# A fused two-layer transformer block: the five step lists that its engines walk, drawn anew

**Profiler page.** One profiled execution on the slowest core, in us unless ns is written; L12 is line 12 of the kernel. 1 busy time (PEld: TensorE's weight loads), 2 busy tenths in 40 slices (PEclk: granted clock), 3 DMA queues, 4 the chain that ended last, 5 costly groups with the idle time before them and its releaser, 6 DMA issues.

```text
span 236.6 us, 4944 instructions
## 1 busy us (share of the span) xinstructions
PE 226.2 (96%) x1776; PEld 174.6 (74%) x1776; DVE 174.2 (74%) x366; ACT 156.9 (66%) x323; POOL 116.6 (49%) x202
## 2 busy tenths in 40 slices
PE   6999999999999999999999999999999989999994
PEld 2689574675666668558679999999996866767673
DVE  3689798998986996999483876478756859585543
ACT  2421783674999889675897838769228876877930
POOL 7237638259106505953549211767636877782000
PEclk9997999999999999999999999999999999999999
DMA  6980000005000000005300000000000000000112
GB/s 214 326 320 3 1 0 4 1 0 200 30 0 8 0 4 6 3 0 195 123 4 0 3 0 1 3 0 3 0 1 3 0 1 0 3 1 7 41 44 94
DMA packets 3642, 9.76 MB, mean 41 GB/s; under 512 B 536, under 2 KB 920, under 8 KB 3360
## 3 DMA queue, kind: packets, MB, share of 16 engines
q1 hardware_dynamic: 3616, 9.41, 11.1%
HBM read 8.23 MB, written 1.05 MB: 39 GB/s over the span
## 4 chain that ended last, share of the span: by engine, by line
PE 73%; POOL 9%; DVE 7%; ACT 4%; issue 4%; POOLq 1%; ACTq 0%; DVEq 0%
PE ring L864 13%; PE ring L858 11%; PE ring L859 10%; PE ring L860 10%; PE psx L997 7%; PE pv L967 5%; PE ring L921 5%; PE ring L1167 3%; DVE nm L1248 3%; PE psx L947 3%; POOL qn L553 2%; PE pv L1156 2%; POOL rn L500 2%; POOL nt L499 1%; PE ring L871 1%
## 5 line engine op out<-in xcount | busy, mean ns | idle before, releaser
L1248 DVE TENSOR_REDUCE nm<-ring 128x2 f32<-128x512 f32 x64 | 40.2, 684 | 3.4 <-PE ring L921 2.6
L643 ACT ACTIVATE ps<-psx 128x1024 f32<-128x1024 f32 x32 | 31.2, 1024 | 6.1 <-PE psx L947 6.0
L858 PE MATMUL ring<-wqkv_hi,xm_hi 128*128 128x512 f32 (+1 forms) x64 | 24.3, 380 | 0.1
L497 POOL TENSOR_TENSOR nt<-ss,rn 128x64 f32<-128x64 f32 (+1 forms) x24 | 7.4, 310 | 30.4 <-DVE rn L1212 29.2
L859 PE MATMUL ring<-wqkv_lo,xm_hi 128*128 128x512 f32 (+1 forms) x64 | 22.3, 348 | 0.0
L860 PE MATMUL ring<-wqkv_hi,xm_lo 128*128 128x512 f32 (+1 forms) x64 | 22.2, 347 | 0.0
L997 PE MATMUL psx<-ident_b 128*128 128x512 bf16 x66 | 19.5, 415 | 2.0 <-POOL ones L479 2.0
L921 PE MATMUL ring<-kstk,qstk 64*128 64x256 f32 x128 | 18.3, 323 | 1.6 <-DVE nm L1248 1.4
L921 PEld LDWEIGHTS ring<-kstk,qstk 64*128 64x128 f32 x128 | 11.7, 184 | 10.5 <-DVE nm L1248 6.2
L858 PE MATMUL ring<-xm_hi,w_sb 128*128 128x256 f32 x64 | 18.6, 291 | 0.1
L860 PE MATMUL ring<-xm_hi,w_sb 128*128 128x256 f32 x64 | 18.1, 283 | 0.0
(11 more groups left out here) (193 smaller groups left out, 660.9 us busy)
## 6 DMA issues: line engine op xcount, KB each, us to landing
stage_a<-in_wada SPq DMA_DIRECT2D x3, 512.0 KB, 7.8
xs<-in_x SPq DMA_DIRECT2D x4, 256.0 KB, 6.8
stage_a<-in_wfc SPq DMA_DIRECT2D x1, 1024.0 KB, 5.0
stage_b<-in_wfc SPq DMA_DIRECT2D x1, 1024.0 KB, 7.4
out<-x SPq DMA_DIRECT2D x4, 256.0 KB, 2.1
stage_b<-in_wqkv SPq DMA_DIRECT2D x1, 768.0 KB, 5.3
stage_a<-in_wqkv SPq DMA_DIRECT2D x1, 768.0 KB, 4.3
row<-in_rows SPq DMA_DIRECT2D x1, 394.0 KB, 7.1
```

Source lines behind the costliest of these rows:

```text
L643: a.activation(ps[:, n % 4], psx[:, n % 2], ACT.Exp).then_inc(exp_done, 1)
L858: mm(dst, lhs[0], rhs[0], start=start, stop=False)
L1248: v.tensor_reduce(nm[:, :, par, p], bank(key).rearrange("p (q n) -> p q n", q=TB), AX.X, ALU.max, negate=True).then_inc(ring_dve, 1)
```

**Timings so far.**

| what | value |
|---|---|
| device time, median of 3 runs | 239.0 us (238.54 to 239.06) |
| span of the profiled execution, first to last instruction | 236.6 us |
| TensorE matmuls busy (PE) | 226.2 us, 96% |
| VectorE busy (DVE) | 174.2 us, 74% |
| ScalarE busy (ACT) | 156.9 us, 66% |
| GpSimd busy (POOL) | 116.6 us, 49% |
| fill matmuls (L997), 66 of them | 19.5 us busy |
| chain that ended last, by engine | PE 73%, POOL 9%, DVE 7%, ACT 4%, issue 4% |

**Reference program.**

```python
# layer 0; ada = silu(cond) @ Wada.T + bada, in six parts
qkv = (ln(x) * (scale1 + 1) + shift1) @ Wqkv.T + qkv_bias
qn, kn = q / norm(q) * sm, k / norm(k)
p = softmax(qn @ kn.T + attn_bias)
x = x + ((p @ v) @ Wproj.T + bproj) * gamma1
h = gelu((ln(x) * (scale2 + 1) + shift2) @ Wfc1.T + bfc1)
x = x + (h @ Wfc2.T + bfc2) * gamma2
# layer 1
qkv = rms_norm(x, cond @ norm_w.T + 1) @ qkv_w.T
q, k = rope(unit(q) * sqrt(scale)), rope(unit(k) * sqrt(scale))
p = softmax(where(mask, q @ k.T, -1e30))
x = x + (p @ v) @ out_w.T
```

**Patch.** The lists of all five engines are put in another order. The steps in them are the same ones, among them all 33 `busy` steps. The diff, cut to the parts of TensorE's, VectorE's and GpSimd's lists that matter here, and the list of the transfers:

```diff
@@ -82,79 +82,79 @@
 SYNC_ORDER = steps("""
-shift0:0 load_w1 load_wout1 shift0:1 shift0:2 shift0:3 load_wqkv1 load_w2 proj1:0 proj1:1 proj1:2 proj1:3
+load_w1 shift0:0 shift0:1 shift0:2 shift0:3 load_wout1 load_w2 load_wqkv1 proj1:0 proj1:1 proj1:2 proj1:3
 """)
...
 TENSOR_ORDER = steps("""
-busy:0 busy:1 busy:2 busy:3 busy:4 busy:5 ada busy:6 normed0:0 busy:7 busy:8 busy:9 busy:10 busy:11 busy:12
-busy:13 qk0:0.0 busy:14 qk0:0.1 normed0:1 ada_rest busy:15 v0:0 v0:1 normed0:2 busy:16 qk0:1.0 qk0:1.1 busy:17
-flag gamma_rows turnq0:0.0 busy:18 turnk0:0.0 branch turnq0:0.1 turnk0:0.1 busy:32 gamma:0 max0:0.0 busy:24
-max0:0.1 busy:25 max0:0.2 gamma:1 busy:26 normed0:3 max0:0.3 busy:27 max0:0.4 busy:28 busy:29 max0:0.5 qk0:2.0
-qk0:2.1 max0:0.6 busy:30 turnq0:1.0 turnq0:1.1 busy:31 max0:0.7 busy:19 turnk0:1.0 busy:20 turnk0:1.1 shift0:0
-gamma:2 max0:1.0 busy:21 busy:22 max0:1.1 busy:23 max0:1.2 score0:0.0 score0:0.1 qk0:3.0 score0:0.2 max0:1.3
-value0:0.0 score0:0.3 max0:1.4 score0:0.4 qk0:3.1 score0:0.5 max0:1.5 value0:0.1 max0:1.6 score0:0.6 score0:0.7
-max0:1.7 value0:0.2 out0:0.0 turnq0:2.0 value0:0.3 shift0:1 turnk0:2.0 turnq0:2.1 gamma:3 turnk0:2.1 out0:0.1
...
-normed1:0 heads0:2 score0:3.0 score0:3.1 v0:3 score0:3.2 score0:3.3 value0:3.0 score0:3.4 score0:3.5 value0:3.1
-normed1:1 proj0:2 score0:3.6 score0:3.7 out0:3.0 fc1:0.0 value0:3.2 value0:3.3 fc1:0.1 fc1:0.2 fc1:0.3 out0:3.1
-fc1:1.0 heads0:3 fc1:1.1 fc1:1.2 proj0:3 normed1:2 fc2:0 normed1:3 fc1:1.3 fc1:2.0 fc1:2.1 fc1:2.2 fc1:2.3
-normed2:0 fc2:1 qk1:0.0 qk1:0.1 fc1:3.0 fc1:3.1 fc1:3.2 fc1:3.3 normed2:1 fc2:2 turn1:0.0 fc2:3 normed2:2 v1:0
-turn1:0.1 qk1:1.0 qk1:1.1 score1:0.0 score1:0.1 normed2:3 v1:1 qk1:2.0 qk1:2.1 v1:2 turn1:1.0 turn1:1.1
-turnp1:0.0 score1:1.0 turnp1:0.1 score1:1.1 turninv1:0 qk1:3.0 value1:0 turn1:2.0 qk1:3.1 turn1:2.1 v1:3
-turnp1:1.0 score1:2.0 turnp1:1.1 score1:2.1 value1:1 turnp1:2.0 turn1:3.0 turn1:3.1 turninv1:1 proj1:0
-score1:3.0 turnp1:2.1 score1:3.1 turninv1:2 value1:2 turnp1:3.0 turnp1:3.1 proj1:1 value1:3 turninv1:3 proj1:2
-proj1:3
-""")
...
-VECTOR_ORDER = steps("""
-silu stats0:0 norm0:0 ada split_wqkv0:0 split_wqkv0:1 split0:0 stats0:1 head_scales qk0:0.0 norm0:1 stats0:2
-qk0:0.1 sums0:0 split0:1 norm0:2 ada_rest v0:0 stats0:3 v0:1 bias_count qk0:1.0 lo0:0.0 qk0:1.1 lo0:0.1 flag
-gamma_rows sums0:1 norm0:3 split0:2 max0:0.0 max0:0.1 max0:0.2 max0:0.3 max0:0.4 lo0:1.0 max0:0.5 lo0:1.1
...
+busy:0 busy:1 busy:2 busy:3 busy:4 busy:5 busy:6 ada busy:7 normed0:0 busy:8 busy:9 busy:10 busy:11 busy:12
+busy:13 busy:14 busy:15 qk0:0.0 qk0:0.1 normed0:1 busy:16 v0:0 busy:17 busy:18 ada_rest flag gamma_rows busy:19
+normed0:2 qk0:1.0 qk0:1.1 busy:20 branch gamma:0 gamma:1 v0:1 turnk0:0.0 turnk0:0.1 turnq0:0.0 turnq0:0.1
+busy:21 normed0:3 max0:0.0 busy:22 max0:0.1 busy:23 max0:0.2 busy:24 busy:25 max0:0.3 qk0:2.0 max0:0.4 busy:26
+busy:27 max0:0.5 busy:28 busy:29 max0:0.6 qk0:2.1 turnk0:1.0 max0:0.7 busy:30 turnk0:1.1 shift0:0 turnq0:1.0
+turnq0:1.1 busy:31 gamma:2 max0:1.0 busy:32 score0:0.0 max0:1.1 score0:0.1 max0:1.2 score0:0.2 score0:0.3
+max0:1.3 value0:0.0 max0:1.4 score0:0.4 qk0:3.0 max0:1.5 score0:0.5 value0:0.1 max0:1.6 qk0:3.1 score0:0.6
+max0:1.7 score0:0.7 turnq0:2.0 value0:0.2 shift0:1 gamma:3 turnk0:2.0 turnk0:2.1 turnq0:2.1 out0:0.0 score0:1.0
...
+proj0:1 heads0:2 normed1:0 score0:3.0 score0:3.1 v0:3 score0:3.2 score0:3.3 proj0:2 value0:3.0 score0:3.4
+score0:3.5 value0:3.1 normed1:1 score0:3.6 score0:3.7 fc1:0.0 out0:3.0 value0:3.2 value0:3.3 fc1:0.1 fc1:0.2
+fc1:0.3 fc1:1.0 out0:3.1 fc1:1.1 heads0:3 fc1:1.2 fc1:1.3 proj0:3 normed1:2 fc2:0 fc1:2.0 fc1:2.1 fc1:2.2
+normed1:3 fc1:2.3 fc2:1 normed2:0 fc1:3.0 fc1:3.1 fc1:3.2 qk1:0.0 fc1:3.3 qk1:0.1 fc2:2 normed2:1 fc2:3
+turn1:0.0 qk1:1.0 turn1:0.1 qk1:1.1 normed2:2 score1:0.0 v1:0 score1:0.1 v1:1 v1:2 qk1:2.0 qk1:2.1 turn1:1.0
+turn1:1.1 turnp1:0.0 score1:1.0 turnp1:0.1 normed2:3 score1:1.1 value1:0 turninv1:0 qk1:3.0 qk1:3.1 turn1:2.0
+turn1:2.1 v1:3 turnp1:1.0 score1:2.0 proj1:0 turnp1:1.1 score1:2.1 turn1:3.0 turninv1:1 turn1:3.1 turnp1:2.0
+score1:3.0 value1:1 turninv1:2 score1:3.1 turnp1:2.1 turnp1:3.0 value1:2 turnp1:3.1 proj1:1 turninv1:3 value1:3
 proj1:2 proj1:3
 """)
...
+VECTOR_ORDER = steps("""
+silu stats0:0 norm0:0 ada stats0:1 split_wqkv0:0 split0:0 split_wqkv0:1 norm0:1 head_scales stats0:2 qk0:0.0
+qk0:0.1 sums0:0 v0:0 bias_count norm0:2 split0:1 ada_rest flag gamma_rows stats0:3 qk0:1.0 qk0:1.1 lo0:0.0
+lo0:0.1 v0:1 norm0:3 split0:2 sums0:1 max0:0.0 max0:0.1 max0:0.2 max0:0.3 qk0:2.0 max0:0.4 max0:0.5 lo0:1.0
...
 POOL_ORDER = steps("""
-const_sel const_v stats0:0 stats0:1 stats0:2 const_stack root0:0 unit0:0.0 unit0:0.1 stats0:3 root0:1 xbias0:0
...
+const_stack const_sel stats0:0 stats0:1 key_scales stats0:2 const_v root0:0 unit0:0.0 unit0:0.1 mask stats0:3
...
```

More of the change, by code:

```diff
@@ L97 @@
[L97 to L101, removed]
@@ new lines @@
+max0:1.7 score0:0.7 turnq0:2.0 value0:0.2 shift0:1 gamma:3 turnk0:2.0 turnk0:2.1 turnq0:2.1 out0:0.0 score0:1.0
+max0:2.0 value0:0.3 max0:2.1 score0:1.1 score0:1.2 max0:2.2 score0:1.3 max0:2.3 score0:1.4 out0:0.1 score0:1.5
+max0:2.4 value0:1.0 max0:2.5 value0:1.1 max0:2.6 heads0:0 value0:1.2 max0:2.7 score0:1.6 score0:1.7 turnk0:3.0
+turnq0:3.0 shift0:2 proj0:0 turnq0:3.1 turnk0:3.1 out0:1.0 score0:2.0 score0:2.1 max0:3.0 value0:1.3 max0:3.1
+v0:2 max0:3.2 score0:2.2 score0:2.3 max0:3.3 out0:1.1 score0:2.4 score0:2.5 max0:3.4 value0:2.0 max0:3.5
@@ new lines @@
+value0:2.1 max0:3.6 score0:2.6 score0:2.7 max0:3.7 heads0:1 value0:2.2 value0:2.3 shift0:3 out0:2.0 out0:2.1
+proj0:1 heads0:2 normed1:0 score0:3.0 score0:3.1 v0:3 score0:3.2 score0:3.3 proj0:2 value0:3.0 score0:3.4
+score0:3.5 value0:3.1 normed1:1 score0:3.6 score0:3.7 fc1:0.0 out0:3.0 value0:3.2 value0:3.3 fc1:0.1 fc1:0.2
+fc1:0.3 fc1:1.0 out0:3.1 fc1:1.1 heads0:3 fc1:1.2 fc1:1.3 proj0:3 normed1:2 fc2:0 fc1:2.0 fc1:2.1 fc1:2.2
+normed1:3 fc1:2.3 fc2:1 normed2:0 fc1:3.0 fc1:3.1 fc1:3.2 qk1:0.0 fc1:3.3 qk1:0.1 fc2:2 normed2:1 fc2:3
@@ L111 @@
+turn1:0.0 qk1:1.0 turn1:0.1 qk1:1.1 normed2:2 score1:0.0 v1:0 score1:0.1 v1:1 v1:2 qk1:2.0 qk1:2.1 turn1:1.0
+turn1:1.1 turnp1:0.0 score1:1.0 turnp1:0.1 normed2:3 score1:1.1 value1:0 turninv1:0 qk1:3.0 qk1:3.1 turn1:2.0
+turn1:2.1 v1:3 turnp1:1.0 score1:2.0 proj1:0 turnp1:1.1 score1:2.1 turn1:3.0 turninv1:1 turn1:3.1 turnp1:2.0
+score1:3.0 value1:1 turninv1:2 score1:3.1 turnp1:2.1 turnp1:3.0 value1:2 turnp1:3.1 proj1:1 turninv1:3 value1:3
+proj1:2 proj1:3
 """)
 VECTOR_ORDER = steps("""
-silu stats0:0 norm0:0 ada split_wqkv0:0 split_wqkv0:1 split0:0 stats0:1 head_scales qk0:0.0 norm0:1 stats0:2
@@ L115 @@
-qk0:0.1 sums0:0 split0:1 norm0:2 ada_rest v0:0 stats0:3 v0:1 bias_count qk0:1.0 lo0:0.0 qk0:1.1 lo0:0.1 flag
-gamma_rows sums0:1 norm0:3 split0:2 max0:0.0 max0:0.1 max0:0.2 max0:0.3 max0:0.4 lo0:1.0 max0:0.5 lo0:1.1
-qk0:2.0 qk0:2.1 max0:0.6 sums0:2 max0:0.7 neg0:0 split0:3 shift0:0 split_wproj max0:1.0 max0:1.1 max0:1.2
-qk0:3.0 max0:1.3 lo0:2.0 max0:1.4 qk0:3.1 max0:1.5 max0:1.6 max0:1.7 lo0:2.1 out0:0.0 neg0:1 shift0:1 sums0:3
-out0:0.1 max0:2.0 max0:2.1 max0:2.2 max0:2.3 max0:2.4 lo0:3.0 max0:2.5 v0:2 max0:2.6 max0:2.7 neg0:2 heads0:0
@@ new lines @@
+qk0:0.1 sums0:0 v0:0 bias_count norm0:2 split0:1 ada_rest flag gamma_rows stats0:3 qk0:1.0 qk0:1.1 lo0:0.0
+lo0:0.1 v0:1 norm0:3 split0:2 sums0:1 max0:0.0 max0:0.1 max0:0.2 max0:0.3 qk0:2.0 max0:0.4 max0:0.5 lo0:1.0
+max0:0.6 qk0:2.1 lo0:1.1 max0:0.7 neg0:0 shift0:0 split0:3 sums0:2 max0:1.0 max0:1.1 max0:1.2 max0:1.3
+split_wproj max0:1.4 qk0:3.0 max0:1.5 lo0:2.0 max0:1.6 qk0:3.1 max0:1.7 neg0:1 lo0:2.1 shift0:1 sums0:3 out0:0.0
+max0:2.0 max0:2.1 max0:2.2 max0:2.3 out0:0.1 max0:2.4 max0:2.5 lo0:3.0 max0:2.6 heads0:0 max0:2.7 neg0:2
@@ new lines @@
+shift0:2 lo0:3.1 proj0:0 stats1:0 out0:1.0 max0:3.0 max0:3.1 v0:2 max0:3.2 max0:3.3 out0:1.1 max0:3.4 max0:3.5
+max0:3.6 max0:3.7 neg0:3 norm1:0 heads0:1 shift0:3 out0:2.0 out0:2.1 proj0:1 heads0:2 stats1:1 v0:3 split1:0
+norm1:1 proj0:2 out0:3.0 split1:1 stats1:2 gelu:0.0 out0:3.1 gelu:0.1 gelu:0.2 heads0:3 gelu:0.3 norm1:2
+gelu:1.0 proj0:3 stats1:3 gelu:1.1 split1:2 gelu:1.2 gelu:1.3 norm1:3 fc2:0 gelu:2.0 gelu:2.1 split1:3 gelu:2.2
+norm2:0 fc2:1 split2:0 gelu:2.3 gelu:3.0 gelu:3.1 gelu:3.2 norm2:1 rsums1:0 rope:0.0 gelu:3.3 rope:0.1 split2:1
@@ L130 @@
+fc2:2 fc2:3 norm2:2 rsums1:1 max1:0.0 split2:2 max1:0.1 rope:1.0 rope:1.1 inv1:0.0 norm2:3 inv1:0.1 turnp1:0.0
+rsums1:2 max1:1.0 turnp1:0.1 split2:3 rope:2.0 rope:2.1 heads1_scaled:0 max1:1.1 inv1:1.0 rsums1:3 rope:3.0
+turnp1:1.0 max1:2.0 rope:3.1 inv1:1.1 proj1:0 inv1:2.0 turnp1:1.1 max1:2.1 inv1:2.1 max1:3.0 turnp1:2.0
+heads1_scaled:1 max1:3.1 turnp1:2.1 turnp1:3.0 inv1:3.0 heads1_scaled:2 inv1:3.1 turnp1:3.1 proj1:1
+heads1_scaled:3 proj1:2 proj1:3
 """)
 SCALAR_ORDER = steps("""
-silu split_wqkv0:0 split_wqkv0:1 normed0:0 square0:0.0 head_scales square0:0.1 normed0:1 normed0:2 hi0:0.0
@@ L134 @@
[L134 to L148, removed]
@@ L149 @@
```

(28 more changed lines are left out.)

**Effect.** New time over old: 1.0183, so slower.

The new lists make the kernel slower: 242.61 us median (242.3 to 243.62, 4 runs) against 238.77 us (237.87 to 239.06, 4 runs) for the kernel before. The ratio is 1.0183, 95% interval 1.0152 to 1.0214.

The account below looks back on a forecast made before the run. TensorE was taken to bound the kernel, busy for 226.2 of 236.6 us. Gains of 0.8, 0.2 and 1.0 us made 239.0 less 2.0, 237.0 us, range 234.6 to 239.9.

Parts of the forecast that it names:

- can only take from: Whole kernel: no instruction goes, so the new lists can only reduce TensorE's 10.4 us outside its busy time.
- 0.8 us for the row maxima: Layer 0's attention: scores or values set between neighbouring `max0` steps shorten TensorE's holds by VectorE's row maxima, gaining 0.8 us.
- 0.2 us for the next stage: Stage after layer 0's row maxima: `heads0:2` and `proj0:2` come earlier, gaining 0.2 us.
- Layer 1: 1.0 us was predicted: Layer 1: `qk1:1.0` goes ahead of `normed2:2` and `v1:0`, batch 1's loop starts about 2 us earlier, gaining 1.0 us.
- "The change leaves both" ends: Head before the first matmul and tail of last residual and store: some 5 us idle together, left by the change.
- The named way to a slower kernel: Layer 0's start: VectorE's earlier steps delay first turns and maxima 3 us, not won back: 240.3 us; slower by over 0.2%: 0.22.
- the work that was moved ahead: Start: gammas, `normed0:3` and two fills precede the first `max0`, delaying it by about what they take; about even.

**Why the prediction was wrong.**

**The main cause, which the prediction did not have.** It forecast 237.0 us, faster than before; the new lists took 242.61 us. It held that the new lists "can only take from" TensorE's 10.4 us of idle time, and gave a term to each stage that had some. The MLP had only 0.15 us of it and so got no term. That step failed: a stage without idle time can get some, and this one cost 4.4 us more than before. GpSimd's list now starts the split of the layer-1 weights about 9 us earlier (140.05 for 149.26 us): it stands ahead of `stats2:0`, a step on the first MLP output, and the old list has it behind. VectorE at that time still has two gelu subtractions and a normalisation to do before it empties the first MLP output. In that stretch GpSimd and VectorE took turns, three GpSimd pieces of 1.33 to 1.74 us and VectorE subtractions of 1.78 us each for 0.68; the bank came free 3.2 us later than without the overlap, TensorE sat idle for 1.8 us, and then its clock stood at 1.2 GHz instead of 2.4 for some 3.4 us. With nothing changed but this split set one step later in GpSimd's list, the kernel took 239.29 us for 242.61: 3.3 of the 3.8 us lost. The split then ran beside VectorE operations that TensorE does not wait for.

The Trainium skill, "SBUF — State Buffer", section "Who interferes with whom", says that a VectorE instruction with two inputs in SBUF contends with a GpSimd instruction that reads SBUF, and that the one that starts second waits until the first has ended. This case's trace agrees: both VectorE subtractions ended 0.55 us behind the end of the GpSimd piece that was under way. Applied to the two lists, the rule would have put this rival into the prediction.

**Of the 3.3 us, idle time and clock.** With four more fill steps set into the idle time the clock stayed at full and the kernel took 241.6 us, 1.0 us less; the 1.7 us that the low clock cost in the records came back only in part, since ScalarE's gelu then held TensorE.

**The order on VectorE** decides who waits. With the first MLP output emptied ahead of the two gelu steps, and the overlap kept, the kernel took 241.13 us, and TensorE waited 1.3 us for the normalisation behind them. So the late bank took both: the split running there, and a VectorE list that has three steps ahead of the emptying.

**Layer 0's attention: 0.8 us for the row maxima and 0.2 us for the next stage were predicted; 0.1 to 0.7 us were gained.** The profiled executions show 1.1 us, the last transposed score at 117.8 for 118.9 us, but part of that is the clock: TensorE was at half clock for 3.4 us near the start of the kernel before, and not in the new one. In an execution with the new order up to there and such a stretch, that score started at 118.8 us, a gain of 0.1 us. An estimate from the other side: of the kernel before, the six executions with a mean clock of 0.993, which one such stretch gives, took 238.78 us in the median, and the twelve with 0.999 or more 238.36 us; 0.4 us off the 1.1 leave 0.7. The mechanism of the 0.8 us was right: the matmuls' wait for the row maxima fell from 1.4 to 0.6 us. The sum was not, as new waits took part of it back: with the stretch on both sides, TensorE's idle time up to that score is 4.7 for 5.15 us. That the profiles' 1.1 us lie so near the predicted 1.0 is luck.

**Layer 1: 1.0 us was predicted, 0.6 us measured.** The loop of batch 1 does start earlier behind the last MLP output: ScalarE's first copy comes 2.4 us behind it (181.22 less 178.8), before 3.7 (179.21 less 175.5). But its `unit1` pair ends 12.5 us after that start, before 11.6: VectorE now does a split between the two row maxima ahead of its rotary steps, which start 3.3 us behind its steps on the row sums, 2.2 before, and GpSimd's second `unit1` waited 0.36 us for the last of them. From the last MLP output to the last `unit1` it is 37.5 us for 38.7, and 0.6 of those 1.2 us are given back behind it (19.8 for 19.2 us to the last residual).

**"The change leaves both" ends: not the tail.** From the start of the last residual to the end of the span it is 4.7 us, 3.2 before, because 8 of the 128 packets of the last store come 1.5 us late. With GpSimd's split moved behind the first MLP output the last residual starts 0.9 us earlier than in the profile of the kernel before, a lead that its half clock near the start may account for, and the kernel is 0.46% slower all the same; its tail is 5.1 us. Another 0.9 us stay in the MLP, with the split moved or not: TensorE waits ahead of the last output's matmuls (`fc2:3`). In the new kernel VectorE's last gelu subtraction, which now has a normalisation, the row sums and a rotary step right ahead of it, ends at 172.65 us, 0.14 us before TensorE goes on; that it is what TensorE waits for was not tested by itself. The cause of the late packets is open: a packet of the instruction queue moves at that moment in all five traces of the new order and not in that of the old one, but with the branch of TensorE's list moved to its old place it still fell into the store (wait for the store 3.0 us).

**The named way to a slower kernel** was late first turns and maxima, as VectorE does `gamma_rows` and `stats0:3` ahead of `lo0:0.0` (240.3 us). Its sign came true for another reason. `stats0:3` stands ahead of `lo0:0.0` in the old list too. The first row maximum is late, by 1.1 us in the profiles and by 2.0 us with the half clock on both sides. TensorE is busy for 2.0 us more up to it (35.12 for 33.08 us), which fits the work that was moved ahead, as the prediction had it. VectorE did not keep the stage late: the 2.0 us are won back by the last transposed score.

**What to carry to other kernels.**

When lists are redrawn, look at the stages that have no idle time as hard as at those that have: compare the long GpSimd steps with what VectorE does at the same time, and follow each bank or buffer that VectorE gives back there. Here the profile showed such a loss as a longer busy time of the same shape (1.78 for 0.68 us), with no wait on either engine, so compare the shortest and the longest duration of a form. An idle time of TensorE in a dense stage can cost more than itself: here the clock fell behind one of 1.8 us, though not behind one of 1.3 us. Before two profiles are compared mark by mark, compare their granted clocks; here a stretch at half clock near the start of one made up part of a gain.

**What was not expected of the hardware.**

Three GpSimd subtractions of 128x512 float32 and VectorE's operations alternated strictly for 4.7 us, one each in turn. A VectorE operation with one input, `norm1:3`, was held too: its first half took 1.36 us, and both halves 1.69 us for 0.73. One that reads a PSUM bank and one input in SBUF was not: with the first MLP output emptied ahead of the gelu steps, that operation started at 142.18 us, beside a GpSimd piece from 141.69 to 142.99 us, and took its usual 0.69 us.

An idle time of 1.8 us, behind dense matmuls at the full clock, was followed by 3.4 us at the half clock; one of 1.3 us, with the first MLP output emptied first, was not. Near the start the clock stood at half for 3.4 us without an idle time ahead: TensorE's busy time has no gap from 5 us up to it in the kernel before, nor in the run with the first MLP output emptied first. In three other executions with the same order up to there it stayed at full.

Transfer packets of 2 KB took 0.084 us; of the eight late ones the first three took 0.23, 0.23 and 0.20 us, in every trace of the new order.
